# Two of sixteen product slices of layer 1 added on GpSimd in place of TensorE

**Profile.** One profiled execution on the slowest core, in us unless ns is written; L12 is line 12 of the kernel. 1 busy time (PEld: TensorE's weight loads), 2 busy tenths in 40 slices (PEclk: granted clock), 3 DMA queues, 4 the chain that ended last, 5 costly groups with the idle time before them and its releaser, 6 DMA issues.

```text
span 2160.9 us, 23151 instructions
## 1 busy us (share of the span) xinstructions
PE 1312.3 (61%) x5706; PEld 914.3 (42%) x5706; DVE 1094.8 (51%) x3123; ACT 628.7 (29%) x1642; POOL 1256.6 (58%) x1315
## 2 busy tenths in 40 slices
PE   5634554332226565233432367999959999999674
PEld 4311332010014444233321255666637777777563
DVE  9535643322222223344432264777745777777577
ACT  0001000000001111000000495666634444443695
POOL 6566776666655566666666411333357888873144
PEclk8656555555558777565555698999968999999565
DMA  1011111111125555444431454555432333333486
GB/s 32 23 29 29 28 32 31 29 31 30 30 61 156 151 154 150 106 125 112 131 99 45 112 150 104 156 153 151 148 83 53 94 94 94 94 94 89 119 218 165
DMA packets 330292, 204.54 MB, mean 95 GB/s; under 512 B 32299, under 2 KB 318704, under 8 KB 330160
## 3 DMA queue, kind: packets, MB, share of 16 engines
q1 hardware_dynamic: 269008, 140.38, 24.8%
q0 software_dynamic: 35280, 49.84, 8.3%
q10 hardware_dynamic: 25872, 12.85, 2.0%
HBM read 124.03 MB, written 78.92 MB: 94 GB/s over the span
## 4 chain that ended last, share of the span: by engine, by line
PE 38%; issue 13%; DVE 8%; another core or an unknown queue 4%; POOL 3%; DVEq 2%; SPq 1%; ACT 1%; DMA 1%; POOLq 0%; ACTq 0%
PE bank L894 10%; PE bank L864 6%; PE bank L887 6%; DVE res L1097 5%; PE bank L817 3%; PE bank L819 3%; PE bank L827 2%; PE bank L857 2%; PE bank L855 2%; PE bank L903 2%; PE bank L871 2%; POOL out L541 2%; DVE woh L1076 2%; DVEq L1091 1%
## 5 line engine op out<-in xcount | busy, mean ns | idle before, releaser
L474 POOL DMA_INDIRECT placed<-pay,pos_i x392 | 396.6, 1012 | 293.4 <-issue 274.2
L469 POOL DMA_INDIRECT gat<-in_x,key_i x392 | 395.8, 1010 | 126.8 <-issue 116.6
L827 PE MATMUL bank<-woh,pw 128*128 128x128 f32 x784 | 150.5, 363 | 257.4 <-DVE woh L1076 159.3
L1097 DVE TENSOR_TENSOR res<-res,bank 128x128 f32 x588 | 168.8, 287 | 268.4 <-remote 80.4
L516 POOL DMA_INDIRECT gat<-x_d,src_i x196 | 254.7, 1300 | 59.0 <-issue 51.8
L827 PEld LDWEIGHTS bank<-woh,pw 128*128 128x128 f32 x784 | 136.2, 266 | 271.2 <-issue 229.1
L996 DVE SCALAR_TENSOR_TENSOR junk<-iota,w_f,bank 128x196 f32<-128x196 f32 x392 | 140.9, 416 | 197.8 <-remote 116.1
L772 PE MATMUL bank<-oh,lower 128*128 128x392 bf16 x196 | 88.8, 453 | 235.1 <-remote 139.2
L894 PE MATMUL bank<-prod,ident 128*128 128x280 f32 x896 | 218.4, 402 | 0.0
L1015 DVE TENSOR_TENSOR pay<-bank,wj 128x512 f32<-128x512 f32 x98 | 67.6, 690 | 278.6 <-remote 191.4
L894 PEld LDWEIGHTS bank<-prod,ident 128*128 128x128 f32 x896 | 171.8, 192 | 47.0 <-issue 0.6
(11 more groups left out here) (155 smaller groups left out, 2408.3 us busy)
## 6 DMA issues: line engine op xcount, KB each, us to landing
pw<-placed SPq DMA_DIRECT2D x588, 68.0 KB, 2.1
pw<-placed SPq DMA_DIRECT2D x98, 272.0 KB
xin<-in_x_t SPq DMA_DIRECT2D x98, 256.0 KB
hot_d<-woh SPq DMA_DIRECT2D x49, 256.0 KB
x_d<-res POOLq DMA_DIRECT2D x49, 256.0 KB, 3.9
oh<-hot_d SPq DMA_DIRECT2D x28, 448.0 KB
placed<-pay SPq DMA_DIRECT2D x28, 448.0 KB
out<-out ACTq DMA_DIRECT2D x49, 256.0 KB, 2.7
```

The costliest lines, as they stand in the source:

```text
L469: pool.indirect_dma_start(gat[:, t, :], None, x, bass.IndirectOffsetOnAxis(ap=key_i[:, 1 - c, t:t + 1], axis=0)).then_inc(s_gat[n // CHUNK ...
L474: pool.indirect_dma_start(placed[c].rearrange("t p r -> (t p) r"), bass.IndirectOffsetOnAxis(ap=pos_i[:, c, t:t + 1], axis=0), pay[i % 4][ ...
L827: ins = pe.matmul(quarter(bank, k), pw[i % 6][:, k, 0:P], woh[i % 3][:, k, :], start=True, stop=True)
L1097: add.up(dve.tensor_tensor(into, into, quarter(bank + k // G, k % G), ALU.add))
```

**Timings so far.**

| what | us |
|---|---|
| median of 3 runs | 2156.48 |
| lowest and highest run | 2154.9, 2169.78 |
| time of the profiled execution | 2162.89 |
| its span in the profile | 2160.9 |

**Computes.**

```python
R = jax.nn.relu(abs_distances[:, None] @ w1 + b1) @ w2 + b2
...
Fj = features[src]
...
acc = acc + _NORM[i] * jnp.einsum('euv,ef,evi,ofi->euo', Rb[..., k], Yf, Fb, C)
...
out = out.at[dst].add(msg)
...
x = _layernorm(x + _L1_gnn_ref(x, edge_weight, edge_attr_3, edge_index, ...), axis=-1)
```

**Patch.** GpSimd gets a third piece of work in each step: when the products of a group are written, it adds slices 14 and 15 to slices 0 and 1, in place, and counts `c_fold`. It does so after the gathers of the group two further on and the small products of the group one further on. TensorE sums fourteen slices, 2 to 13 first, then 0 and 1, and waits for `c_fold` before slice 0.

```diff
+        c_fold = sem("c_fold")
...
-            for g in range(NU + 1):
+            def fold_3(g):
+
+                pool.wait_ge(c_prod, g + 1)
+                first = prod[g % 2][:, :, 0:2, :]
+                pool.tensor_tensor(first, first, prod[g % 2][:, :, 14:16, :], ALU.add).then_inc(c_fold, 1)
+
+            for g in range(NU + 2):
                 if g < NU:
                     gather_3(g)
-                if g >= 1:
+                if 1 <= g <= NU:
                     features_3(g - 1)
+                if g >= 2:
+                    fold_3(g - 2)
...
             def sums(g):
                 pe.wait_ge(c_prod, g + 1)
                 wait(pe, c_scal, g - 1)
-                for v in range(16):
+                for v in (*range(2, 14), 0, 1):
+                    if v == 0:
+                        pe.wait_ge(c_fold, g + 1)
                     ins = pe.matmul(psum[3 + g % 2][:, 0:40 * U].rearrange("p (t u) -> p t u", t=U), ident[:, :], prod[g % 2][:, :, v, :],
-                                    start=v == 0, stop=v == 15)
+                                    start=v == 2, stop=v == 1)
                 ins.then_inc(c_sum, 1)
```

**Forecast.** TensorE bounds the kernel before at 13.63 us per group; with the fold GpSimd does, at 14.47. 0.84 us more over some 25 groups gives 21 us, against TensorE's gain of 1 or 2: 2178 us, range 2164 to 2196.

**Outcome.** New time over old: 1.0077, so slower.

The changed kernel takes 2177.11 us (median of 23 runs, 2171.61 to 2188.95); the kernel before, measured beside it, takes 2160.7 us (median of 23 runs). The ratio is 1.0077, with a 95% interval of 1.0061 to 1.0093: about 16.6 us slower.

The account below looks back on a forecast made before the run.

Parts of the forecast that it names:

- TensorE bounds the kernel before, at 13.63 us a group, and GpSimd stands right behind it: Middle of layer 1: TensorE's sums, scatter and radial matmuls make 13.63 us per group; GpSimd waits only 0.55 of it.
- TensorE's 12.69: Layer 1's period in us if TensorE stayed the bound: two slices fewer take 0.94 us off 13.63.
- The fold takes about 1.39 us: On GpSimd, adding 560 elements per partition takes about 1.39 us, judged from 512 elements added in 1268 ns.
- GpSimd then needs 14.47 us and becomes the bound: Per group in layer 1, GpSimd's 13.08 us plus the fold's 1.39 exceed TensorE's former time; the period grows by 0.84.
- 25 steps at 0.84 us give 21 us: The longer period counts only for the some 25 groups in which gathers are still being issued, giving 21 us.
- The chances: For the whole kernel: faster by over 1% 0.04, within 1% 0.42, slower by over 1% 0.54.
- TensorE's gain shows only in the last two groups: At the stage's end, TensorE's shorter sums gain 1 or 2 us, which a slower hand-off to the fold may use up.
- TensorE should not wait for the fold: The fold comes right behind the small products, before TensorE has begun that group's sums, so no wait arises.
- Contention may stretch the fold: On GpSimd, the fold may be stretched as gathers are, one taking 0.95 us and the next 2.69.

**Why the prediction was right in its direction and its time.**

The main cause of the measured loss of 0.77% is the addition on GpSimd. With the fold alone put into the kernel before, its result unused and TensorE still summing sixteen slices, the kernel took 1.0079 times the time of before. In a typical step the two slices less give back 0.52 us (13.63 to 13.11 us, with fourteen slices and no fold), and the fold costs 0.97 (13.11 to 14.08). Most of the 0.97 is VectorE's small operation that writes `fk`, which the fold holds: 1.35 us in place of 0.44. Moving the fold to where it doesn't hold `fk` did not bring the time back (1.0072), since one gather more then came behind VectorE's products.

- **TensorE bounds the kernel before, at 13.63 us a group, and GpSimd stands right behind it.** Right. With one gather of seven left out of the kernel before, the time did not move (0.9994). With two slices left out and no fold, the step fell to 13.11 us and not to TensorE's 12.69. What stands there is a loop over two engines: VectorE's string from the reduction of the small products to the end of the large ones, 11.70 us, and 1.41 us of waiting for GpSimd's next small products.
- **The fold takes about 1.39 us, from an addition of 512 elements in 1268 ns.** Right: the median is 1366 ns. It is not stretched in any step (1398 ns at most).
- **GpSimd then needs 14.47 us and becomes the bound.** Right in that TensorE no longer sets the step and GpSimd waits for no engine in the typical one. The size was off, and this is the term that missed: 14.08 us in the typical step, 14.06 on average, a growth of 0.56 us and not 0.84. The sum took the stretched gathers as fixed lengths. They are holds by VectorE and depend on the phase: before, 1.36 us for a gather beside VectorE's operation that makes the messages' payload and 2.69 for the first one beside the products; in the changed kernel 1.12 and 2.58. These two give back 0.35 of the missing 0.39 us. GpSimd's string without holds is 11.53 us, and the two held gathers end at fixed times behind the start of VectorE's products, so that VectorE's 12.68 us and its wait of 1.41 fill the step just as well.
- **25 steps at 0.84 us give 21 us.** Measured are 0.56 us in 27 steps, 15.1 us; the ratio times 2160.7 us says 16.6. The sum had no term for TensorE's clock: in three steps of 15.20 us and one of 17.94 the sums of fourteen slices took 8.76 to 9.31 us in place of 6.77. With the fold alone and sixteen slices the average step was 13.90 us, against 14.06. The forecast of 2178 us lies 0.9 us beside the measured 2177.11 partly by luck: the three runs it started from had a median 4.2 us below that of all 23. The chances leaned the wrong way by a little, 0.54 for over 1% slower, where the loss is 0.77%.
- **TensorE's gain shows only in the last two groups and a slower hand-off may use it up.** It did: from the last small products to the start of the last sum matmul both kernels take 20.7 us (1978.2 to 1998.9 and 1995.9 to 2016.6).
- **TensorE should not wait for the fold.** Right: no row of its waits names it.
- **Contention may stretch the fold.** It is there, the other way round: the fold holds VectorE's `fk`, 1.35 us in place of 0.44. This lengthened VectorE's string from 11.70 to 12.68 us, which the prediction did not see. With one gather fewer and `fk` still held the changed kernel stayed at 1.0089, while one gather fewer and the fold moved behind the third gather gave 0.9936. How the 1.0089 splits between the held `fk` and TensorE's lower clock no run shows.

On the last point the Trainium skill bears, in "SBUF — State Buffer", section "Who interferes with whom": a VectorE instruction with two inputs in SBUF contends with a GpSimd instruction that reads SBUF, the ports that they share are an exclusive lock, and the order of issue decides who blocks. The trace agrees for `fk`, whose two inputs are halves of `kp` in SBUF: it ends 0.31 us behind the fold. By the same section a VectorE instruction with at most one input in SBUF, outside the modes that use both port pairs, does not contend. The trace agrees here too: moved beside VectorE's scatter additions, which have one input in PSUM, the fold took 1.38 us and left them at 2.87 us for seven, as in the kernel before.

**What to carry to other kernels.**

Before work is moved off the busiest engine, read its new owner's wait ahead of each step in that very stage: GpSimd had 0.55 us of 13.63 to spare and was given 1.37, although its busy share of the span was 58%. Treat a stretched operation as a wait and ask what releases it, since its length changes with the phase and it does not add up like work. When two limits have nearly the same length, relieving one can show nothing: relieve both at once, and each alone, before calling either the cause.

**What the runs showed of the hardware.**

- GpSimd's gathers take longer beside VectorE's products, which have two SBUF inputs: 0.95 us otherwise, mostly 1.98 to 2.71 us for the first and 1.70 for the second one beside the products (2.02 + 3.09 us of VectorE). It is a hold: the first ended 2.83 to 2.85 us and the second 4.83 to 4.86 us behind the start of the products, though the first had started 0.08 to 1.21 us behind it. Beside the scatter additions from PSUM gathers stay at 0.95.
- The hold works both ways: the fold held VectorE's 0.44 us operation for 1.35 us.
- TensorE's granted clock fell to 0.50 (1.2 GHz of 2.4) after it had waited for the radial copies in a step, 0.70 us in the one shown, and 28 sum matmuls took 9.24 us in place of 6.77. In the changed kernel three steps of 15.20 us and one of 17.94, among those of 14.08, hold such slow sums. So shorter TensorE work that only opens a gap can take longer in the end.
